# Linear attention, hand-scheduled: the first projection by weight parts, with new orders of roundings, loads, the last query piece and the first low parts

## The chip, the cores and the metric

One Trainium2 chip with 8 cores, in two dies of four. Every core runs the same program on its own copy of the data; no core waits for another. The metric is device microseconds of the slowest core. A core has TensorE (PE; its weight loads are shown apart as PEld), VectorE (DVE), ScalarE (ACT), GpSimd (POOL) and SyncE (SP), which issues the loads. Each engine takes its own list of instructions strictly in order, and semaphores tie the lists together.

## The reference, cut to what matters

A linear-attention layer, a feed-forward layer, a latent-attention layer and the feed-forward layer again, each on normalised rows and added back to x. Only the first layer is touched:

```python
Q = jax.nn.relu(proj(wq)) / SCALE
K = jax.nn.relu(proj(wk)) / SCALE
V = proj(wv)
U = jax.nn.silu(proj(wu))
KV = jnp.einsum('bhld,bhle->bhde', K, V)
O = jnp.einsum('bhld,bhde->bhle', Q, KV)
O = _srms_norm(O, SRMS_SCALE) * U
O = O.transpose(0, 2, 1, 3).reshape(B, L, D)
return jnp.einsum('bld,ed->ble', O, wo)
```

x has 1024 rows of 256 per batch, with 16 heads of 16.

## The kernel before, in words

The 1024 rows are eight tiles of 128 (`TPB`), in two halves of four (`HALF`). The first layer is `linear_attention`. Its work is laid out as five hand-written lists, one for each engine; nothing reorders them, so what stands ahead of an instruction on its engine delays it, whether or not it needs the result.

Products are made in three terms: a value is rounded to a high part (`_hi`), and the rest is the low part (`_lo`); hi by hi, lo by hi and hi by lo are summed in PSUM. The columns of the weights are the parts K, U, V, Q and O.

**The opening.** SP loads x tile 0, x tile 1, then the weight parts K, U, V, then the other x tiles (`load_x`), then Q and O, then the feed-forward weights. DVE takes statistics of each x tile (`x_statistics`), POOL turns them into an inverse deviation, DVE normalises (`x_normalise`), PE transposes the tile (`turn_xn`), ACT rounds it (`turned_hi`), and DVE makes its low part (`turned_lo`). ACT rounds the weight parts (`weights_hi`); DVE makes the low parts of K and U, POOL that of V (`weights_lo`). `project(t)` is 12 matmuls in three passes: each pass has two of 512 columns for K and U together and two of 256 for V, 1536 columns in all. Its first pass for tile 0 waits for K and U together, then for V. In the loop over t, ACT copies K and U out (L486, L487), and after tile 0 it waits for the loads of Q and O and rounds them (L492). PE goes `project(t)`, the turns of the next tile, `sum_kv(t - 1)`. At t = 3, 4 and 6 ACT also rounds feed-forward weights; the one at t = 6 waits for a product that POOL makes when the down weights have landed (L333).

**The end of the stage.** PE makes four query pieces, `queries(0)` to `queries(3)` (six matmuls of 512 columns, L547), which ACT copies out (`query_out`, L506). `attend(t)` (L608) multiplies the queries of tile t by the summed K and V; tiles 0 to 3 need pieces 0 and 1, tiles 4 to 7 also pieces 2 and 3. For each tile ACT squares the result (`squares`, L513), and DVE runs `gated(t)`: a multiply (L399) and a sum over heads (L401). When a half is summed, ACT takes a square root (`lengths`, L518) and DVE inverts it (`invert_lengths`, L408 and L410); POOL scales the half's tiles with it (L330), PE turns them (`turn_o`, L617), ACT rounds (`output_hi`, L474), DVE makes the low part (`output_lo`, L414), and `project_out` (L630) multiplies by O. DVE then adds to x (L420) and takes the next layer's statistics (L151, L158), and normalises (L174). The feed-forward layer begins when all engines are through; its first PE work is the turn at L947.

Of the kernel before, what the change touches and what calls it, by code (L numbers as in the profile page):

```python
# [21 lines left out]
P = 128  # L22
B, S, D = 2, 1024, 256
CORES = 8
OWN_STEP = CORES // B
KD = D // P
TPB = S // P
HALF = TPB // 2
# [151 lines left out]
def linear_attention(L):  # L180
    nc, ins = L.nc, L.ins
    with ExitStack() as ctx:
# [69 lines left out]
        def _(sp):  # L252
# [8 lines left out]
            load_x(0)  # L261
            load_x(1)
            for part, name, loaded in zip((K, U, V), ("wk_t", "wu_t", "wv_t"), kuv_loaded):
                sp.dma_start(w_raw[:, :, part], kd(name)).then_inc(loaded, 16)
            for i in range(2, len(groups)):
                load_x(i)
# [82 lines left out]
        def _(dve):  # L349
# [17 lines left out]

            x_statistics(0)
            x_statistics(1)
            x_normalise(0)  # L370
            x_normalise(1)
            weights_lo(1, K)
            turned_lo(0)
            weights_lo(2, U)
            turned_lo(1)
# [46 lines left out]
            for t in halves[0]:  # L422
                gated(t)
            invert_lengths(0)
            for t in halves[1]:
                gated(t)
            output_lo(0)
            output_lo(1)
            invert_lengths(1)
# [24 lines left out]
        def _(act):  # L454
# [15 lines left out]
            def output_hi(t):  # L470
                act.wait_ge(ot_done, t + 1)
                if t >= 2:
# [3 lines left out]
                                     ).then_inc(ot_hi_done, 1)  # L476

            weights_hi(K, kuv_loaded[0])
            weights_hi(U, kuv_loaded[1])
            turned_hi(0)  # L480
            weights_hi(V, kuv_loaded[2])
            for t in range(TPB):
# [5 lines left out]

                if t == 0:
                    act.wait_ge(qo_loaded, 16 * 2)  # L490
                    for part in (Q, O):
                        nc.scalar.activation(w_hi[:, :, part], w_raw[:, :, part], ACT.Copy).then_inc(w_hi_done, 1)  # L492
# [30 lines left out]
            for t in halves[0]:  # L523
                squares(t)
                if t == 3:
                    query_out(3)
# [16 lines left out]
        def _(pe):  # L543
# [19 lines left out]
            def project(t):  # L563
                pe.wait_ge(xt_hi_done, t + 1)
                if t >= 2:
                    pe.wait_ge(u_copied, t - 1)
                    pe.wait_ge(v_copied, t - 1)
                at = slice(t * P, (t + 1) * P)
                for n, (x, w) in enumerate(((xt_hi, w_hi), (xt_lo, w_hi), (xt_hi, w_lo))):
                    if n == 1:  # L570
                        pe.wait_ge(xt_lo_done, t + 1)
                    for dst, part in ((ku_b[t % 2], KU), (v_b[t % 2][:, 0:D], V)):
                        if n == 0 and t == 0:
                            pe.wait_ge(w_hi_done, 2 if part is KU else 3)
                        if n == 2 and t == 0:
                            pe.wait_ge(*((ku_lo_done, 2) if part is KU else (w_lo_done, 1)))
                        for kk in range(KD):
                            mm = nc.tensor.matmul(dst, x[:, kk, at], w[:, kk, part], start=(n == 0 and kk == 0),
                                                  stop=(n == 2 and kk == KD - 1))
                mm.then_inc(kuv_done, 1)  # L580

# [53 lines left out]
            for t in range(TPB):  # L635

                if t != 1 and t + 1 < TPB:
                    turn_xn(t + 1)
                project(t)
                if t == 1:  # L640
                    turn_xn(t + 1)
                if t >= 1:
                    sum_kv(t - 1)
# [9 lines left out]
            for t in halves[0]:  # L653
                attend(t)
                if t == 3:
                    queries(3)
# [1182 lines left out]
```

## Time and profile before

| | us |
|---|---|
| median of 3 runs | 227.71 (227.23 to 227.75) |
| the profiled execution | 227.97 |
| span of its slowest core (core 6, the one on the page; core 7 has the same) | 226.2 |
| spans of the eight cores | 225.0 to 226.2 |
| what lies outside the span | 1.8 |
| PE, DVE, ACT, POOL busy, share of the span | 93%, 69%, 57%, 41% |

A busy share is a mean over stages with different limits, so the stage that the change touches, the first 54 us, is read on its own in the timeline. Times there run from the core's first instruction. In brackets stands how long the engine sat idle before an instruction and what released it.

### The profile page before, as it was taken

The page shows a single profiled execution, that of the slowest core. Times are in us where ns is not written, and L with a number is a line of the kernel's source. Part 1 is how long each engine was busy: PE and PEld are TensorE (multiplying, and loading weights), DVE is VectorE, ACT ScalarE, POOL GpSimd, SP SyncE. Part 2 cuts the span into 40 slices and gives each one's busy share as a digit, 9 for nine tenths or more (in the row PEclk, how much of TensorE's full clock was granted, in tenths as well). Part 3 has the DMA queues.
Part 4 walks back from the last instruction along what each step waited for, and adds up shares of the span by engine and source line. Part 5 has one row for each costly group of instructions (what it writes and reads, how often), then busy time and mean ns, then how long its engine had stood idle before and what let it go on. Part 6 is the DMA issues. An engine that isn't in the chain of part 4 may idle for free.

```text
span 226.2 us, 4888 instructions; the slowest of 8 cores (225.0 to 226.2 us)
## 1 busy us (share of the span) xinstructions
PE 210.1 (93%) x1787; PEld 180.8 (80%) x1787; DVE 156.7 (69%) x393; ACT 128.6 (57%) x270; POOL 91.9 (41%) x157
## 2 busy tenths in 40 slices
PE   6769999888999999999999988999999999799994
PEld 6559988686888988887788666888888987699893
DVE  3655321896578365667879679999999999674453
ACT  2532766635534333344375379899899898643351
POOL 4417399443020000900465636775766745102000
PEclk9997999999999999999999999999999999999998
DMA  6979695001993000000000014959969799500001
GB/s 140 271 205 198 122 212 122 2 4 32 313 269 131 0 0 3 0 1 0 4 0 0 3 44 100 135 120 148 91 149 143 83 145 141 116 4 0 3 0 46
DMA packets 54776, 19.80 MB, mean 88 GB/s; under 512 B 44384, under 2 KB 54752, under 8 KB 54752
## 3 DMA queue, kind: packets, MB, share of 16 engines
q1 hardware_dynamic: 54752, 19.49, 44.6%
q8 instruction: 14, 0.23, 0.5%
q14 instruction: 10, 0.08, 0.1%
HBM read 11.36 MB, written 0.26 MB: 51 GB/s over the span
## 4 chain that ended last, share of the span: by engine, by line
DVE 24%; PE 18%; issue 5%; DMA 2%; POOL 1%; ACT 1%; DVEq 0%; POOLq 0%
DVE wide L1387 7%; DVE pair L1371 5%; DVE b_half_min L1362 4%; PE pair L1096 3%; DVE b_p_lo L1379 3%; PE pair L1754 2%; DMA b_p_lo<-wide 2%; PE pair L1611 2%; PE one L759 2%; PE one L1105 2%; PE one L1694 1%; PE pair L772 1%; DVE b_neg_max L1371 1%; DVE wide L1394 1%; PE pair L1600 1%
## 5 line engine op out<-in xcount | busy, mean ns | idle before, releaser
L1660 PE MATMUL pair<-b_kq 128*128 128x512 f32 x144 | 40.3, 405 | 2.2 <-DVE wide L1387 1.8
L1660 PEld LDWEIGHTS pair<-b_kq 128*128 128x128 f32 x144 | 24.7, 189 | 6.7 <-POOL b_kq L1282 1.5
L165 POOL TENSOR_TENSOR ln_var_eps<-ln_mv,eps 128x1 f32<-128x1 f32 (+3 forms) x13 | 2.6, 199 | 57.3 <-DVE ln_mv L158 57.2
L1694 PEld LDWEIGHTS one<-b_v,b_p_hi 128*128 128x128 f16 x384 | 17.4, 98 | 5.3 <-issue 5.3
L1694 PE MATMUL one<-b_v,b_p_hi 128*128 128x64 f16 x384 | 19.1, 193 | 1.4 <-DMA b_p_lo<-wide 1.4
L1525 ACT ACTIVATE pair<-pair,b_neg_max 128x1024 f32<-128x1024 f32 x15 | 16.3, 1088 | 5.8 <-DVE b_neg_max L1371 5.8
L1694 PE MATMUL one<-b_v,b_p_lo 128*128 128x64 f16 x192 | 18.5, 193 | 0.0
L1387 DVE TENSOR_TENSOR wide<-pair,wide 128x1024 f16<-128x1024 f32 x15 | 18.3, 1220 | 0.0
L967 PE MATMUL pair<-f_xt_hi,gu_hi 128*128 128x512 f32 x44 | 17.6, 400 | 0.3 <-ACT f_xt_hi L923 0.3
L930 ACT ACTIVATE f_gate<-pair,gate_s 128x512 f32<-128x512 f32 (+1 forms) x12 | 8.3, 689 | 16.8 <-PE pair L967 16.8
L967 PE MATMUL pair<-f_xt_hi,gu_lo 128*128 128x512 f32 x44 | 17.4, 396 | 0.0
L1694 PEld LDWEIGHTS one<-b_v,b_p_lo 128*128 128x128 f16 x192 | 17.0, 98 | 0.0
L873 DVE SCALAR_TENSOR_TENSOR f_hid<-pair,up_s,f_gate 128x512 f32<-128x512 f32 (+1 forms) x12 | 9.0, 748 | 9.5 <-ACT f_gate L930 9.5
L1544 ACT ACTIVATE wide<-pair 128x1024 f16<-128x1024 f32 x15 | 15.4, 1024 | 0.0
L933 ACT ACTIVATE f_h_hi<-f_hid 128x512 fp32r<-128x512 f32 (+1 forms) x12 | 7.6, 631 | 12.8 <-DVE f_hid L873 12.8
L1371 DVE CUSTOM_DVE_ANT_0 pair<-pair,mask,b_half_min 128x512 f32<-128x512 f32 x16 | 12.1, 759 | 2.7 <-PE pair L1660 0.5
L982 PE MATMUL one<-dn_hi,f_h_hi 128*128 128x256 f32 x48 | 13.5, 287 | 0.1
L967 PE MATMUL pair<-f_xt_lo,gu_hi 128*128 128x512 f32 x44 | 13.5, 395 | 0.0
L1290 POOL TENSOR_TENSOR b_r_sum<-b_row_sum,b_minus_one 128x2 f32<-128x2 f32 x16 | 11.1, 697 | 5.6 <-ACT wide L1525 5.6
L1280 POOL CAST b_kq<-b_q_raw 128x256 fp32r<-128x256 f32 x14 | 5.6, 399 | 19.1 <-ACT b_q_raw L1511 19.1
L982 PE MATMUL one<-dn_lo,f_h_hi 128*128 128x256 f32 x48 | 13.2, 281 | 0.0
L1525 ACT ACTIVATE wide<-pair,b_neg_max 128x512 f32<-128x512 f32 (+1 forms) x17 | 12.1, 711 | 1.0 <-DVE b_neg_max L1371 1.0
(221 smaller groups left out, 625.7 us busy)
## 6 DMA issues: line engine op xcount, KB each, us to landing
wide<-in_w_proj SPq DMA_DIRECT2D x1, 2048.0 KB, 13.7
wide<-in_w_dq_nope_t SPq DMA_DIRECT2D x1, 1536.0 KB, 8.1
x_res<-in_x SPq DMA_DIRECT2D x3, 256.0 KB, 6.6
wide<-in_gate_t SPq DMA_DIRECT2D x2, 320.0 KB, 6.3
wide<-in_up_t SPq DMA_DIRECT2D x2, 320.0 KB, 4.3
wide<-in_down_t SPq DMA_DIRECT2D x1, 640.0 KB, 6.1
w_dk<-in_w_dk_nope_t SPq DMA_DIRECT2D x1, 512.0 KB, 9.6
w_dv<-in_w_dv_t SPq DMA_DIRECT2D x1, 512.0 KB, 11.3
```

The lines of the kernel that those rows point to most:

```text
L873: nc.vector.scalar_tensor_tensor(out=hid[rows, t % 2, :], in0=up[rows, :], scalar=L.up_s[rows, t:t + 1], in1=gate[rows, t % 2, :], op0=ALU ...
L930: nc.scalar.activation(gate[to, t % 2, :], g_b[t % 2][rows, :], ACT.Silu, scale=L.gate_s[rows, t:t + 1]).then_inc(gated, 1)
L967: mm = nc.tensor.matmul(dst, wt[:, kk, w], xt[:, kk, chunk(c)], start=(part == 0 and kk == 0 and n == 0), stop=(part == 1 and kk == KD - 1))
L982: mm = nc.tensor.matmul(y_of(i), h[:, t, i * P:(i + 1) * P], w[:, t, :], start=(t == 0 and n == 0 and i % 2 == 0), stop=(t == FT and n == ...
L1290: nc.gpsimd.tensor_tensor(r_sum[:, h % PT, :], row_sum[:, h % PT, :], minus_one[:, :], ALU.pow).then_inc(r_sum_done, 1)
L1362: nc.vector.tensor_reduce(half_min[:, h % 2:h % 2 + 1], s_b[1][h % 2][:, 0, :], AX_X, ALU.min).then_inc(half_min_done, 1)
L1371: nc.vector.tensor_tensor_reduce(out=s, in0=s, in1=L.mask[:, :, :].rearrange("p r n -> p (r n)"), scale=1.0, scalar=half_min[:, h % 2:h % ...
L1387: nc.vector.tensor_tensor(rows_lo[:, h % 2, :], s_b[1][h % 2].rearrange("p a n -> p (a n)"), rows_hi[:, h % 2, :], ALU.subtract).then_inc( ...
L1525: nc.scalar.activation(dst, src, ACT.Exp, scale=-1.0, bias=neg_max[:, h % 2, i:i + 1], accum_out=row_sum[:, h % PT, i:i + 1]).then_inc(exp ...
L1544: nc.scalar.activation(rows_hi[:, h % 2, :], s_b[1][h % 2].rearrange("p a n -> p (a n)"), ACT.Copy).then_inc(rows_hi_done, 1)
L1660: mm = nc.tensor.matmul(s_b[i][h % 2][:, a, :], q[:, h % 2, own], keys[:, a * CH:(a + 1) * CH], start=(n == 0), stop=(n == len(terms) - 1))
L1694: mm = nc.tensor.matmul(dst, pr[:, h % PT, first_block[i] + k, :], v16[:, k, v:v + RKV], start=(k == 0 and n == 0), stop=(k == last and n ...
```

## The change

It changes seven orders within the first layer and nothing that is computed.

- Loads: x tile 1 moves behind the weight part U.
- ACT: the rounding of tile 0 goes ahead of those of K and U; the rounding of Q and O moves from behind tile 0 to behind tile 1.
- DVE: tile 0 is normalised and its low part made first; the statistics of tile 1 come behind the low part of K, its normalising behind the low part of U.
- PE: tile 0 is projected by `project_first`: K high, U high, the low tile by K and U, K low, U low, then the turn of tile 1, then the three passes of V. Each piece waits for its own part. The turn of tile 1 was ahead of all of it.
- PE and ACT: the last query piece goes behind `attend(1)` instead of behind `attend(3)`, and its copy behind `squares(1)` instead of behind `squares(3)`.
- DVE: `gated(4)` goes ahead of the first half's inversion, and the first low part of the outputs ahead of `gated(7)`.

```diff
             load_x(0)
-            load_x(1)
             for part, name, loaded in zip((K, U, V), ("wk_t", "wu_t", "wv_t"), kuv_loaded):
                 sp.dma_start(w_raw[:, :, part], kd(name)).then_inc(loaded, 16)
+                if part is U:
+                    load_x(1)
...
             x_statistics(0)
+            x_normalise(0)
+            turned_lo(0)
+            weights_lo(1, K)
             x_statistics(1)
-            x_normalise(0)
+            weights_lo(2, U)
             x_normalise(1)
-            weights_lo(1, K)
-            turned_lo(0)
-            weights_lo(2, U)
             turned_lo(1)
...
             for t in halves[0]:
                 gated(t)
+            gated(HALF)
             invert_lengths(0)
-            for t in halves[1]:
-                gated(t)
+            gated(HALF + 1)
+            gated(HALF + 2)
             output_lo(0)
+            gated(HALF + 3)
             output_lo(1)
...
+            turned_hi(0)
             weights_hi(K, kuv_loaded[0])
             weights_hi(U, kuv_loaded[1])
-            turned_hi(0)
             weights_hi(V, kuv_loaded[2])
...
-                if t == 0:
+                if t == 1:
                     act.wait_ge(qo_loaded, 16 * 2)
...
                 squares(t)
-                if t == 3:
+                if t == 1:
                     query_out(3)
...
+            def project_first():
+
+                pe.wait_ge(xt_hi_done, 1)
+                at = slice(0, P)
+                for part in (K, U):
+                    pe.wait_ge(w_hi_done, 1 if part is K else 2)
+                    for kk in range(KD):
+                        nc.tensor.matmul(ku_b[0][:, part], xt_hi[:, kk, at], w_hi[:, kk, part],
+                                         start=(part is K and kk == 0), stop=False)
+                pe.wait_ge(xt_lo_done, 1)
+                for kk in range(KD):
+                    nc.tensor.matmul(ku_b[0], xt_lo[:, kk, at], w_hi[:, kk, KU], start=False, stop=False)
+                for part in (K, U):
+                    pe.wait_ge(ku_lo_done, 1 if part is K else 2)
+                    for kk in range(KD):
+                        nc.tensor.matmul(ku_b[0][:, part], xt_hi[:, kk, at], w_lo[:, kk, part], start=False,
+                                         stop=(part is U and kk == KD - 1))
+                turn_xn(1)
+                for n, (x, w) in enumerate(((xt_hi, w_hi), (xt_lo, w_hi), (xt_hi, w_lo))):
+                    if n != 1:
+                        pe.wait_ge(*((w_hi_done, 3) if n == 0 else (w_lo_done, 1)))
+                    for kk in range(KD):
+                        mm = nc.tensor.matmul(v_b[0][:, 0:D], x[:, kk, at], w[:, kk, V], start=(n == 0 and kk == 0),
+                                              stop=(n == 2 and kk == KD - 1))
+                mm.then_inc(kuv_done, 1)
...
             for t in halves[0]:
                 attend(t)
-                if t == 3:
+                if t == 1:
                     queries(3)
```

The order at three places. First PE in the opening, before the change: the turns of both tiles, then the three passes of tile 0.

```order
L559 MATMUL pair0<-ident,ln_xn 128x128 [waits a_ln_out]
L559 MATMUL pair0<-ident,ln_xn 128x128
L559 MATMUL pair0<-ident,ln_xn 128x128 [waits a_ln_out]
L559 MATMUL pair0<-ident,ln_xn 128x128
L578 MATMUL pair1<-w_hi,a_xt_hi 128x512 [waits a_w_hi_done,a_xt_hi_done]
L578 MATMUL pair1<-w_hi,a_xt_hi 128x512
L578 MATMUL pair2<-w_hi,a_xt_hi 128x256 [waits a_w_hi_done]
L578 MATMUL pair2<-w_hi,a_xt_hi 128x256
L578 MATMUL pair1<-w_hi,a_xt_lo 128x512 [waits a_xt_lo_done]
```

And with the change, from the same turn of tile 0 (`pair1` takes K and U, `pair2` takes V):

```order
L562 MATMUL pair0<-ident,ln_xn 128x128 [waits a_ln_out]
L562 MATMUL pair0<-ident,ln_xn 128x128
L588 MATMUL pair1<-w_hi,a_xt_hi 128x256 [waits a_w_hi_done,a_xt_hi_done]
L588 MATMUL pair1<-w_hi,a_xt_hi 128x256
L588 MATMUL pair1<-w_hi,a_xt_hi 128x256 [waits a_w_hi_done]
L588 MATMUL pair1<-w_hi,a_xt_hi 128x256
L592 MATMUL pair1<-w_hi,a_xt_lo 128x512 [waits a_xt_lo_done]
L592 MATMUL pair1<-w_hi,a_xt_lo 128x512
L596 MATMUL pair1<-w_lo,a_xt_hi 128x256 [waits a_ku_lo_done]
```

K's first product no longer stands behind U's rounding or behind the turn of tile 1, and all of V's products stand behind those of K and U.

Second, PE around the last query piece, with the change (`pair0` takes the piece, `pair1` tiles 0 and 1, `pair2` tiles 2 and 3; before, all eight matmuls of tiles 0 to 3 stood ahead of the six of the piece):

```order
L633 MATMUL pair1<-a_kv,a_q_t 128x128 [waits a_v_copied,a_q_copied,a_u_copied,a_kv_masked]
L633 MATMUL pair1<-a_kv,a_q_t 128x128 x3
L550 MATMUL pair0<-a_xt_hi,w_hi 128x512 [waits a_q_copied]
L550 MATMUL pair0<-a_xt_hi,w_lo 128x512
L550 MATMUL pair0<-a_xt_lo,w_hi 128x512
L550 MATMUL pair0<-a_xt_hi,w_hi 128x512
L550 MATMUL pair0<-a_xt_hi,w_lo 128x512
L550 MATMUL pair0<-a_xt_lo,w_hi 128x512
L633 MATMUL pair2<-a_kv,a_q_t 128x128 x4
L633 MATMUL pair1<-a_kv,a_q_t 128x128 [waits a_ou_done,a_q_copied]
```

Tiles 2 and 3 now wait behind the piece, and tile 4 comes right behind tile 3.

Third, DVE from `gated(3)` on, before the change:

```order
L399 TENSOR_TENSOR a_u<-pair2,a_u 128x256 [waits a_u_copied,a_o_squared]
L401 TENSOR_REDUCE a_ssq<-a_sq 128x16
L408 TENSOR_SCALAR a_kept<-a_length 128x64 [waits a_len_done]
L410 RECIPROCAL a_r_len<-a_kept 128x64 [waits a_len_kept]
L399 TENSOR_TENSOR a_u<-pair1,a_u 128x256 [waits a_u_copied,a_o_squared]
L401 TENSOR_REDUCE a_ssq<-a_sq 128x16
```

With the change:

```order
L400 TENSOR_TENSOR a_u<-pair2,a_u 128x256 [waits a_u_copied,a_o_squared]
L402 TENSOR_REDUCE a_ssq<-a_sq 128x16
L400 TENSOR_TENSOR a_u<-pair1,a_u 128x256 [waits a_u_copied,a_o_squared]
L402 TENSOR_REDUCE a_ssq<-a_sq 128x16
L409 TENSOR_SCALAR a_kept<-a_length 128x64 [waits a_len_done]
L411 RECIPROCAL a_r_len<-a_kept 128x64 [waits a_len_kept]
```

The inversion of the first half, which POOL's scaling waits for, now stands behind `gated(4)`.

## Rows read from the trace of the kernel before

**Rows 1.** Cores view: span and mean granted TensorE clock.

```profile
core 0: 225.0 us, clock 0.990
...
core 7: 226.2 us, clock 0.985
```

**Rows 2.** Timeline, PE on cores 0, 1 and 7: first turn of the feed-forward layer.

```profile
52.49 0.74 PE L947 MATMUL pair<-ident,ln_xn 128*128 128x128 f32 x5 [0.58 <-PEq L182]
...
52.92 1.06 PE L947 MATMUL pair<-ident,ln_xn 128*128 128x128 f32 x8 [0.58 <-PEq L182]
...
54.56 1.06 PE L947 MATMUL pair<-ident,ln_xn 128*128 128x128 f32 x8 [0.59 <-PEq L182]
```

**Rows 3.** Timeline, core 7, opening: start, duration, engine, line, operation, tiles.

```profile
8.28 0.63 ACT L462 ACTIVATE w_hi<-w_raw 128x512 fp32r<-128x512 f32 x1 [1.38 <-DMA w_raw<-in_wu_t]
...
10.57 1.28 POOL L301 TENSOR_TENSOR w_lo<-w_raw,w_hi 128x512 fp32r<-128x512 f32 x1 [4.90 <-ACT w_hi L462]
...
13.70 1.48 PE L578 MATMUL pair<-w_hi,a_xt_hi 128*128 128x512 f32 x4
14.98 1.14 PE L578 MATMUL pair<-w_hi,a_xt_lo 128*128 128x512 f32 x4
15.96 0.87 PE L578 MATMUL pair<-w_lo,a_xt_hi 128*128 128x512 f32 x4
```

**Rows 4.** Windows, core 7: length; busy PE, PEld, DVE, ACT, POOL; clock, DMA.

```profile
5.40:8.60 3.20, 0.81 (x6) 0.34 (x4) 1.10 (x2) 0.95 (x2) 0.27 (x1) 1.00 0.81 171
8.60:12.00 3.40, 2.67 (x7) 1.76 (x8) 2.18 (x7) 1.49 (x4) 1.28 (x1) 0.52 1.02 318
...
15.50:17.50 2.00, 2.00 (x16) 1.84 (x14) 0.41 (x4) 0.55 (x3) 0.90 (x2) 0.98 0.92 242
```

**Rows 5.** Timeline, core 6: the rounding of Q and O, and tile 2's projection.

```profile
14.13 1.15 ACT L492 ACTIVATE w_hi<-w_raw 128x512 fp32r<-128x512 f32 x2 [2.80 <-DMA w_raw<-in_wo_t]
...
15.60 0.96 PE L578 MATMUL pair<-w_hi,a_xt_hi 128*128 128x512 f32 x4 [2.00 <-ACT a_xt_hi L466]
```

**Rows 6.** Timeline, core 6, end of the stage, to the first low parts.

```profile
38.04 1.95 PE L608 MATMUL pair<-a_kv,a_q_t 128*128 128x128 f32 x16
...
38.73 0.78 ACT L513 ACTIVATE a_sq<-pair 128x256 f32<-128x256 f32 x2
...
39.74 0.48 PE L547 MATMUL pair<-a_xt_hi,w_hi 128*128 128x512 f32 x1
...
40.46 0.41 DVE L399 TENSOR_TENSOR a_u<-pair,a_u 128x256 f32<-128x256 f32 x1
...
41.39 0.60 ACT L506 ACTIVATE a_q_t<-pair 128x512 f32<-128x512 f32 x1 [0.37 <-PE pair L547]
...
41.90 0.26 ACT L518 ACTIVATE a_length<-a_ssq 128x64 f32<-128x64 f32 x1
...
42.04 2.05 PE L608 MATMUL pair<-a_kv,a_q_t 128*128 128x128 f32 x16 [0.69 <-ACT a_q_t L506]
...
42.41 0.55 DVE L410 RECIPROCAL a_r_len<-a_kept 128x64 f32<-128x64 f32 x1
...
43.21 0.42 DVE L399 TENSOR_TENSOR a_u<-pair,a_u 128x256 f32<-128x256 f32 x1 [0.24 <-ACT a_sq L513]
...
44.35 0.38 ACT L474 ACTIVATE a_ot_hi<-pair 128x256 fp32r<-128x256 f32 x1
...
45.85 0.74 DVE L414 TENSOR_TENSOR a_ot_lo<-pair,a_ot_hi 128x256 fp32r<-128x256 f32 x2
...
46.32 0.51 PE L630 MATMUL pair<-w_hi,a_ot_lo 128*128 128x256 f32 x2 [0.79 <-DVE a_ot_lo L414]
```

**Rows 7.** Timeline, core 6, DVE: last statistics, and the normalising that ends the stage.

```profile
51.80 0.18 DVE L158 BATCH_NORM_AGGREGATE ln_mv<-ln_stats 128x2 f32<-128x6 f32 x1
...
53.15 0.73 DVE L174 TENSOR_SCALAR ln_xn<-x_res,ln_mv,ln_rstd 128x256 f32<-128x256 f32 x2 [0.39 <-POOL ln_rstd L167]
```

**Rows 8.** Timeline, core 1, POOL: the product that ACT's rounding at t = 6 waits for.

```profile
27.54 3.50 POOL L333 TENSOR_TENSOR wide<-wide,dn_s 128x1536 f32<-128x1536 f32 x1 [4.76 <-DMA dn_s<-in_down_s]
```

More of the change, by code:

```diff
@@ L572, in project @@
                     for dst, part in ((ku_b[t % 2], KU), (v_b[t % 2][:, 0:D], V)):
[L573 to L576, printed above, removed]
                         for kk in range(KD):
@@ L635, in _ @@
             for t in range(TPB):
+                if t == 0:
+                    project_first()
+                    continue
                 if t != 1 and t + 1 < TPB:
```

## The prediction

> **What bounds the kernel now.** I read the cores view first. The time is that of the slowest core, and the cores differ: core 0 spans 225.0 us, core 7 226.2 [rows 1]. Then I looked for the place where they part. At the first turn of the feed-forward layer core 0 stands at 52.49, core 1 at 52.92 and core 7 at 54.56 [rows 2], so core 7 is 2.07 us behind core 0 there, more than the 1.2 us at the end. The first layer is where a core becomes the slowest. It has two parts that the change touches.
>
> In the opening, PE is the limit, at a low clock. On core 7 the granted clock was 1.00 (2.4 GHz) from 5.40 to 8.60 while PE was busy only 0.81 of 3.20 us. It was 0.52 in the next stretch, though PE was busy 2.67 of 3.40 us, and 0.98 again from 15.50 [rows 4]; 0.50 is the level of 1.2 GHz. A pass of `project(1)` takes 1.28 us at the low level (13.70 to 14.98) and about 0.7 at the high one (0.87 less the 0.2 by which 1.48 is longer than 1.28, the end of the last matmul) [rows 3]. `project(1)` ends at 15.96 + 0.70 = 16.66. Core 6 had another trouble: ACT waited 2.80 us for the load of O, and PE 2.00 us for the rounding of tile 2 behind it [rows 5].
>
> At the end of the stage, DVE is the limit. PE waits 0.79 us for DVE's first low part [rows 6], and from there DVE works almost without a gap to the last statistics at 51.80 and the normalising at 53.15 that closes the stage [rows 7].
>
> **The opening, step by step.** I take core 7, the last to leave the stage.
>
> Loads and ACT: x tile 1 goes two places back and arrives later, K and U up to one 0.5 us issue earlier (my estimate; the rows bound it by 0 and by the 1.38 us that ACT waited for U). V keeps its place. Tile 0's rounding runs while ACT waits for the weights, so it costs nothing; if K came before it, it would cost about 0.4.
>
> PE: K's first product runs while U is awaited. U is rounded at 8.28 + 0.63 = 8.91 [rows 3], or 8.4 with the earlier load. Behind it stand U high (512 columns), the low tile by K and U (1024), K low and U low (1024): 2560 of the 1536 columns of a pass, 1.67 x 1.28 = 2.1 us at the low clock. Then come two turns (0.4), V's first two passes (1024 columns, 0.85) and V's last (512 columns, 0.43). From 8.4 to 8.9 that ends at 12.2 to 12.7. V's low part, on POOL at 10.57 + 1.28 = 11.85 [rows 3], is ready before its turn. So `project(1)` starts at 12.5 instead of 13.70. The four matmuls more than before stream no more columns, so I count nothing for them; their weight loads run beside the matmul ahead, as PEld's busy time beside PE's shows [rows 4].
>
> DVE: tile 1's statistics now stand ahead of U's low part. If x tile 1 came where U came before, at 8.28, U's low part would be done some 1.4 us later, at 9.7, when PE is still in the high parts. Covered.
>
> The clock: I take its return where it was, at about 15.45, so 2.95 us of `project(1)` run low, 2.30 passes; 0.70 pass at 0.7 gives 15.95 against 16.66. **Gain 0.7 us.** If the clock stays low throughout, it ends at 12.7 + 3.84 = 16.54, gain 0.1. If it is high throughout, at 14.6, gain 2.0, but then core 1 is the slowest: its down product ends at 27.54 + 3.50 = 31.04 [rows 8], ACT's rounding waits for that, and the loads behind it do not come earlier. Core 1 is 1.64 us ahead of core 7 [rows 2], and the gain ends there.
>
> Q and O rounded behind tile 1: the wait of 2.80 us on core 6 then delays only tile 3's rounding. It recovers up to 2.0 us on core 6 and takes it out of the race; core 7 does not gain, since there PE was late itself. The feed-forward roundings keep their places.
>
> **The end of the stage, step by step** (core 6 [rows 6, 7]). Four `attend` take 39.74 - 38.04 = 1.70 us, 0.425 each, and six matmuls of the query piece, from 39.74; its copy starts 1.65 after its first matmul, and the next matmul may follow 1.45 after it, 0.2 before the last one's end. Four pairs of `gated` take 45.85 - 43.21 = 2.64, 0.66 each, and an inversion 42.96 - 42.16 = 0.80 from the square root's end.
>
> 1. The piece now starts at 38.04 + 0.85 = 38.89, its copy runs 40.54 to 41.14, and `attend(2)` starts at 40.34. From an attend to its squares is 38.73 - 38.04 = 0.69, so squares(2) could start at 41.03; behind the copy they start at about 41.07, and `gated(2)` 0.41 later: 41.48 against 40.46. **DVE loses 1.0 us** with nothing else in its list.
> 2. `gated(3)` and its sum follow as before, so the square root goes from 41.90 to 42.92. ACT's squares(4) stand behind it, at 42.92 + 0.26 = 43.18, though `attend(4)` starts at 41.2 instead of 42.04. So `gated(4)` starts at 43.59 against 43.21.
> 3. The inversion now stands behind `gated(4)`, a pair of 0.66 us. The inverse lengths are ready at 43.59 + 0.66 + 0.80 = 45.05 against 42.41 + 0.55 = 42.96: 2.1 later.
> 4. From there POOL, PE and ACT need 44.35 - 42.96 = 1.39 to the first rounding and 0.38 for it. The first low part can start at 46.82. DVE has done `gated(5)` and `gated(6)` by 45.05 + 1.32 = 46.37 and waits 0.45. Then `gated(7)` and the second low part end at 48.2, against 45.85 + 0.74 = 46.59.
> 5. Of the 1.6 us, 0.2 go into small gaps of DVE before 51.80. **The stage ends 1.5 us later.** Bounds: 1.2 if those gaps take more, 1.8 if PE or POOL, both late too, add waits.
>
> PE's 0.69 us wait ahead of `attend(4)` [rows 6] does go; it is covered by ACT's order, and buys nothing.
>
> **Sum.** +1.5 - 0.7 = +0.8 us on the slowest core. All cores pay the end alike, so I carry it one to one; at the ratio of rows 1 to rows 2 (1.2 of 2.07) it would be +0.5. Against the profiled execution, 227.97, that is 228.8; against the median of the runs, 227.71, which lies 0.26 lower, **228.5 us**.
>
> **Rivals.**
>
> *The clock stays low longer.* The first projection is now five groups of matmuls with waits between. On core 7 the clock fell after a stretch with little PE work [rows 4], and a thinner opening could cost the same again later. `project(1)` would end at 12.5 + 3.84 = 16.34, and with half of `project(2)` low (1.5 passes x 0.58 = 0.87) the opening loses 0.55: +2.05, 229.8 us. Against it: at the low clock each group takes twice as long, which closes most of the gaps. The Trainium skill ("TensorE: Matmul & The Clock Gate", What's actually happening) says that the throttled clock is the default and that activity releases it, and (HAM oscillation) that work in bursts with waits between is throttled again at each. By that rule this rival would be the outcome; rows 4 agree that the clock falls after a thin stretch, and no row shows the cut-up order.
>
> *The opening yields all it can.* High clock on core 7 and no stall on core 6: gain 1.6, where core 1's down weights set the end. With +1.5 that is -0.1: 227.6. For it: on core 6 PE sat idle for 2.00 us before the product of tile 2, held by one load [rows 5].
>
> *The end of the stage gains.* This ends on the other side. PE's wait of 0.69 goes, and if PE and not DVE set the end, all of it is won: -0.7 - 0.7 = -1.4, 226.3 us. It decides at the first low part: if PE comes to it after DVE, this is right. Against it: PE waited 0.79 for DVE there [rows 6].
>
> *The loads do not move as issued.* If x tile 1 comes late enough to hold U's low part, and K and U no earlier, the opening gains nothing: +1.5, 229.2.
>
> **How the numbers follow.** About 0.3% (0.68 us) is what a measurement of this kernel can tell from no change: below 227.03 is faster, above 228.39 slower. My forecast gets 45%, and its own range, 227.9 to 229.0 (opening 0.1 to 1.2, end 1.2 to 1.8, carried whole or by half), lies on both sides of that line: 27 slower, 18 the same. Low clock 18, slower. Full opening 20: 17 the same, 3 faster. Gaining end 10, faster. Late loads 7, slower. Slower 52, same 35, faster 13. The range of 227.2 to 229.6 leaves out the gaining end, the edge of the full opening, and the worse half of the low clock.
>
> **What would show it.** Right: on most cores the first projection begins with K's columns before U is rounded, and `project(1)` starts about a microsecond earlier; DVE idles about 1 us ahead of `gated(2)` and 0.5 ahead of the first low part; from the last query piece to the turn of the feed-forward layer takes 1.5 us more. Wrong: no such gap ahead of `gated(2)`; a granted clock of 0.5 past 17; or the first product of POOL's scaling no later, counted from `attend(0)`, than before.

## The result

The changed kernel takes **230.25 us** (median of 4 runs, 228.68 to 230.53) against 227.73 for the kernel before: ratio 1.0100, 95% interval 1.0065 to 1.0136. It is slower, as forecast, but by three times the amount: +2.5 us where +0.8 stood in the sum, and above the range of 227.2 to 229.6. In some executions of the comparisons below, of the kernel before too, several cores show a lower clock and the time is 14 to 24 us longer; the ratios leave these out, the medians do not.

The profiled execution took 230.37 us. These are two cores of the cores view, then the first turn of the feed-forward layer in the timeline of PE, on cores 0, 4 and 7 ([rows 1] and [rows 2] of before):

```profile
core 2: 228.6 us, clock 0.985
...
core 7: 227.7 us, clock 0.977
```

```profile
54.22 1.06 PE L975 MATMUL pair<-ident,ln_xn 128*128 128x128 f32 x8 [0.59 <-PEq L182]
...
54.32 0.84 PE L975 MATMUL pair<-ident,ln_xn 128*128 128x128 f32 x6 [0.59 <-PEq L182]
...
56.61 1.06 PE L975 MATMUL pair<-ident,ln_xn 128*128 128x128 f32 x8 [0.59 <-PEq L182]
```

Core 7 is again the last to leave the first layer, at 56.61 against 54.56: 2.05 us later. To see which half of the stage this comes from, it is cut here at `gated(0)`, the first gated product on DVE. In us, from the timeline of each core:

| core | `gated(0)` before | after | from there to the first FFN turn, before | after |
|---|---|---|---|---|
| 0 | 37.42 | 36.98 | 15.07 | 17.24 |
| 1 | 37.84 | 38.83 | 15.08 | 17.21 |
| 2 | 38.56 | 38.72 | 15.07 | 17.08 |
| 3 | 38.76 | 37.97 | 15.06 | 17.04 |
| 4 | 38.51 | 38.15 | 15.06 | 16.17 |
| 5 | 37.67 | 38.20 | 15.07 | 16.94 |
| 6 | 39.14 | 37.63 | 15.07 | 16.18 |
| 7 | 39.49 | 39.41 | 15.07 | 17.20 |

So the opening gave the slowest core 0.08 us where 0.7 was forecast, and the end of the stage costs 1.1 us on cores 4 and 6 but 1.9 to 2.2 on the other six, where 1.5 was forecast for all.

**The opening after.** Timeline of core 7, from U's products to the second tile (compare [rows 3]), by engine:

```profile
8.13 0.51 PE L588 MATMUL pair<-w_hi,a_xt_hi 128*128 128x256 f32 x2 [0.60 <-ACT w_hi L465]
...
8.94 1.34 PE L596 MATMUL pair<-w_lo,a_xt_hi 128*128 128x256 f32 x4
11.55 0.69 PE L562 MATMUL pair<-ident,ln_xn 128*128 128x128 f32 x2 [1.27 <-DVE ln_xn L174]
11.89 0.78 PE L603 MATMUL pair<-w_hi,a_xt_hi 128*128 128x256 f32 x2
...
13.32 1.48 PE L577 MATMUL pair<-w_hi,a_xt_hi 128*128 128x512 f32 x4
...
10.15 1.34 DVE L174 TENSOR_SCALAR ln_xn<-x_res,ln_mv,ln_rstd 128x256 f32<-128x256 f32 x1 [0.72 <-POOL ln_rstd L167]
...
10.09 1.26 POOL L302 TENSOR_TENSOR w_lo<-w_raw,w_hi 128x512 fp32r<-128x512 f32 x1
```

U's products begin at 8.13, as hoped, and the three groups for K and U are done by 10.3. Then PE waits 1.27 us for the normalised tile 1. That instruction on DVE took 1.34 us. On core 0, where V was rounded later, the two stand the other way round:

```profile
9.63 0.41 DVE L174 TENSOR_SCALAR ln_xn<-x_res,ln_mv,ln_rstd 128x256 f32<-128x256 f32 x1 [0.72 <-POOL ln_rstd L167]
...
9.84 1.33 POOL L302 TENSOR_TENSOR w_lo<-w_raw,w_hi 128x512 fp32r<-128x512 f32 x1 [0.25 <-ACT w_hi L465]
```

On core 0 DVE's instruction starts 0.21 us ahead of POOL's and takes 0.41 us. On the seven other cores the two start almost together and it takes 1.34 to 1.46: on six POOL's starts 0.01 to 0.07 us ahead, on core 2 DVE's starts 0.05 us ahead and is slow all the same:

```profile
9.76 1.46 DVE L174 TENSOR_SCALAR ln_xn<-x_res,ln_mv,ln_rstd 128x256 f32<-128x256 f32 x1 [0.72 <-POOL ln_rstd L167]
9.81 1.26 POOL L302 TENSOR_TENSOR w_lo<-w_raw,w_hi 128x512 fp32r<-128x512 f32 x1
```

On all seven DVE's record ends 0.14 or 0.15 us behind the end of POOL's. That POOL holds DVE up is read here from rows alone; the experiments try it.

On core 7 the clock was low over this time, as before [rows 4], and it came back later: the last window, 15.50 to 17.50, has 0.90 where it had 0.98. Windows of core 7:

```profile
8.60:12.00 3.40, 2.09 (x10) 1.41 (x8) 2.13 (x5) 0.63 (x1) 2.33 (x3) 0.57 0.94 281
12.00:15.50 3.50, 3.50 (x15) 3.11 (x14) 1.98 (x9) 1.04 (x3) 0.90 (x2) 0.50 1.05 301
15.50:17.50 2.00, 2.00 (x16) 1.87 (x14) 1.37 (x8) 0.49 (x2) 0.50 (x2) 0.90 0.97 261
```

**The end after.** Timeline of core 7, DVE and PE (compare [rows 6], which are core 6's: there `gated(0)` stood at 39.14, here at 39.41):

```profile
41.68 0.42 DVE L400 TENSOR_TENSOR a_u<-pair,a_u 128x256 f32<-128x256 f32 x1 [0.86 <-ACT a_sq L516]
...
43.69 0.42 DVE L400 TENSOR_TENSOR a_u<-pair,a_u 128x256 f32<-128x256 f32 x1 [0.60 <-ACT a_sq L516]
...
44.58 0.55 DVE L411 RECIPROCAL a_r_len<-a_kept 128x64 f32<-128x64 f32 x1
...
45.88 1.16 PE L642 MATMUL pair<-ident,a_u 128*128 128x128 f32 x4 [2.35 <-POOL a_u L331]
...
46.77 0.42 DVE L415 TENSOR_TENSOR a_ot_lo<-pair,a_ot_hi 128x256 fp32r<-128x256 f32 x1 [0.38 <-ACT a_ot_hi L477]
...
47.77 0.42 DVE L415 TENSOR_TENSOR a_ot_lo<-pair,a_ot_hi 128x256 fp32r<-128x256 f32 x1
```

DVE's steps are the forecast ones. What the forecast did not look at is PE: it waits 2.35 us ahead of the first output turn (`turn_o(0)`), on every core. Windows of core 7 and then of core 4 show what follows; the clock is the third number from the right:

```profile
44.00:46.00 2.00, 0.12 (x1) 0.12 (x2) 1.97 (x8) 0.38 (x1) 0.79 (x2) 1.00 0.00 0
46.00:48.00 2.00, 1.86 (x9) 1.49 (x10) 1.62 (x6) 1.16 (x4) 1.56 (x3) 0.65 0.02 4
48.00:50.00 2.00, 2.00 (x12) 2.00 (x11) 1.62 (x5) 0.53 (x2) 0.96 (x2) 0.50 0.00 0
```

```profile
44.00:46.00 2.00, 1.24 (x8) 0.88 (x9) 1.61 (x6) 0.91 (x3) 2.00 (x4) 1.00 0.00 0
46.00:48.00 2.00, 2.00 (x19) 1.97 (x17) 1.97 (x7) 0.84 (x4) 0.52 (x2) 1.00 0.02 4
```

On core 7 the granted clock falls to 0.50 (1.2 GHz) behind the wait, and the output projection, with its low parts and additions on DVE behind it, runs at half speed. Core 4 had the same wait and kept 1.00 (2.4 GHz). The six cores whose clock fell are the six that lost 1.9 to 2.2 us. Before, PE's longest wait here was 0.79 us [rows 6], and no core's clock fell.

**Behind the stage.** Core 2, the slowest of this execution, left the first layer 0.8 us ahead of core 7. It lost its place in the last stage, where PE waited for a transposing transfer:

```profile
186.82 0.22 PE L1722 MATMUL one<-b_v,b_p_hi 128*128 128x64 f16 x2 [1.49 <-DMA b_p_lo<-wide]
...
198.19 0.22 PE L1722 MATMUL one<-b_v,b_p_hi 128*128 128x64 f16 x2 [0.94 <-DMA b_p_lo<-wide]
```

Core 7 waited for none of these. Before, all eight cores waited, 1.06 to 1.76 us each. From the first FFN turn to the end of the span it is 172.8 us on core 2 and 171.1 on core 7 (171.6 before).

### The profile page after: what moved, and what is told of

It is laid out like the page before. It is cut to its first block, busy times and chain, and to the rows that moved or that the text cites. A ratio compares the mean times of both kernels' runs of the same rounds, so it can differ in the third digit from the quotient of the medians.

```text
span 228.6 us, 4896 instructions; the slowest of 8 cores (225.0 to 228.6 us)
## 1 busy us (share of the span) xinstructions
PE 210.6 (92%) x1791; PEld 182.3 (80%) x1791; DVE 158.2 (69%) x393; ACT 128.7 (56%) x270; POOL 92.1 (40%) x157
## 4 chain that ended last, share of the span: by engine, by line
DVE 21%; PE 19%; DMA 5%; issue 4%; POOL 1%; ACT 1%; DVEq 0%; POOLq 0%
DVE wide L1415 6%; DMA b_p_lo<-wide 5%; DVE pair L1399 5%; DVE b_half_min L1390 4%; PE pair L1124 3%; DVE b_p_lo L1407 3%; PE pair L1782 2%; PE one L1722 2%; PE pair L1639 2%; PE one L787 2%; PE one L1133 2%; PE pair L800 1%; PE pair L1688 1%; DVE b_neg_max L1399 1%; PE pair L1628 1%
## 5 line engine op out<-in xcount | busy, mean ns | idle before, releaser
L174 DVE TENSOR_SCALAR ln_xn<-x_res,ln_mv,ln_rstd 128x256 f32<-128x256 f32 x24 | 10.4, 474 | 4.1 <-POOL ln_rstd L167 4.0
```

The source lines that it names most:

```text
L174: L.nc.vector.tensor_scalar(L.xn[:, s, :], L.tile(t), L.mv[:, s, 0:1], L.rstd[:, s:s + 1], ALU.subtract, ALU.mult).then_inc(norm.out, 1)
```

## The experiments

Fifteen kernels, five rounds each. A ratio is to the kernel before, timed beside it; its median was 227.37 to 227.97 us in these comparisons, so the ratios compare better than the medians. "End" is the way from `gated(0)` to the first FFN turn.

**1. The opening alone.** The change, with the query piece, the inversion and the low parts put back as before.

> The first half of the change alone: loads, first projection by parts, weight roundings as in the change; query piece, inversion and low parts as before. Theory A (collision): normalising tile 1 on DVE runs beside the low part of V on POOL and takes 1.3 to 1.5 us in place of 0.41 on most cores, TensorE waits about 1.7 us for the turn of tile 1 with V's products behind it, so the slowest core reaches its first FFN turn 0 to 0.3 us earlier than before: 227.4 to 227.8 us, no difference. Theory B (as forecast): 0.7 us earlier, 227.0 us.

Measured 227.63 us, ratio 0.9995 (0.9976 to 1.0014). The normalising took 1.34 to 1.35 us on all eight cores; the end 15.04 to 15.07. So this half of the change is worth nothing as it stands. Where the products ran at full rate, most of the price is paid one tile later. On core 0 `project(1)` starts at 11.96, but DVE is then late with tile 2 too, and PE waits for it again:

```profile
14.79 0.44 PE L560 MATMUL pair<-ident,ln_xn 128*128 128x128 f32 x2 [0.55 <-DVE ln_xn L174]
```

**2. The same without the overlap.**

```diff
+            pool.wait_ge(norm.out, 2)
             weights_lo(3, V)
```

> The opening of the change alone, with POOL waiting for the normalising of tile 1 ahead of the low part of V, so that the two no longer run at once. Theory A (collision): normalising tile 1 takes 0.41 us on every core, the turn of tile 1 begins about 0.9 us earlier, the first pass of project(1) 0.7 to 0.9 us earlier than in the run without the wait, and the time is 0.6 to 0.9 us lower than that run's: 226.7 to 227.0 us. Theory C (the loss comes from the load order or the clock): the normalising is short, but the first FFN turn and the time stay within 0.2 us of the run without the wait.

Measured 226.89 us, ratio 0.9962 (0.9944 to 0.9981): as theory A said. Core 7, DVE, POOL and PE:

```profile
9.95 0.41 DVE L174 TENSOR_SCALAR ln_xn<-x_res,ln_mv,ln_rstd 128x256 f32<-128x256 f32 x1 [0.72 <-POOL ln_rstd L167]
...
10.44 1.28 POOL L302 TENSOR_TENSOR w_lo<-w_raw,w_hi 128x512 fp32r<-128x512 f32 x1 [0.53 <-DVE ln_xn L174]
...
12.11 1.33 PE L576 MATMUL pair<-w_hi,a_xt_hi 128*128 128x512 f32 x4
```

One wait on POOL, and nothing else, brings the normalising to 0.41 or 0.42 us on all eight cores. On core 7 `project(1)` starts at 12.11, against 12.98 in experiment 1, where V's products ran at the low rate. On core 6, where they ran at full rate, it starts at 11.75, little ahead of the 11.96 of core 0 in experiment 1, for PE now waits 0.28 us for V's low part; but the turn of tile 2 comes at 14.05 instead of 14.79. `gated(0)` lies at 37.66 in the mean of the cores (38.07 in experiment 1); the slowest core of this profile, core 2 at 39.30 with a low clock, gained nothing. A wait added makes the kernel faster.

**3. The end alone.** The kernel before with the changed order of the query piece (PE and ACT) and of DVE.

> The second half of the change alone: query piece behind tile 1, gated(4) ahead of the inversion, first low part ahead of gated(7); opening as before. Theory A (wait and clock): TensorE waits 2.35 us ahead of the first output turn on every core, its granted clock then falls to 0.5 for 2 to 4 us on most cores; from gated(0) to the first FFN turn it is 17.0 to 17.2 us there and 16.2 us on a core that keeps its clock, against 15.07 before: 229.5 to 229.9 us. Theory B (as forecast, no clock): 16.6 us on all cores, 229.2 us.

Measured 229.44 us, ratio 1.0080 (1.0055 to 1.0106). All cores wait 2.35 us. Cores 0 and 6 kept the clock and need 16.17 us for the end; four cores 16.91 to 17.23; and cores 3 and 5, whose clock stayed low longest, 18.30 and 18.32, which theory A had not named. On core 5 the windows read 0.77, 0.50, 0.50 and 0.52 from 44 to 52.

**4. The end alone, with PE kept busy.**

```diff
+            keep_busy(L, kv_b[0], 18)
             turn_o(0)
```

> The second half of the change alone, and 18 transposes of the identity by TensorE into a free bank, put where it waits 2.35 us ahead of the first output turn (at 0.12 us each they fill about 2.2 us of the wait). Theory A (clock): the granted clock stays at 1.0 on all cores, gated(0) to the first FFN turn is 16.1 to 16.3 us on all, and the time is 228.6 to 229.0 us, 0.9 us under the run without the transposes. Theory D (the extra 1.0 us comes from the order on ACT and DVE, and the clock is only its companion): 17.0 to 17.2 us and 229.5 to 229.9 us, as without them.

Measured 228.94 us, ratio 1.0049 (1.0025 to 1.0073). The end takes 16.16 to 16.18 us on all eight cores. Core 0, windows over the same part of the stage:

```profile
44.00:46.00 2.00, 1.62 (x15) 1.38 (x14) 1.97 (x8) 0.38 (x1) 0.80 (x2) 1.00 0.00 0
46.00:48.00 2.00, 1.86 (x14) 1.49 (x15) 1.61 (x6) 1.08 (x4) 1.55 (x3) 1.00 0.01 4
48.00:50.00 2.00, 1.81 (x15) 1.61 (x15) 1.97 (x7) 0.80 (x3) 0.97 (x2) 1.00 0.00 0
```

Products that compute nothing take the clock's part of the loss away in the trace; 1.1 us of pure order stays. Theory D falls. By the times alone (1.0080 and 1.0049) the difference would not be clear; experiments 12 to 14 make it so.

**5 to 7. The three moves at the end, one at a time,** each in the kernel before: the query piece behind tile 1 (`if t == 1` for `if t == 3`, on PE and ACT); `gated(HALF)` ahead of `invert_lengths(0)`; `output_lo(0)` ahead of `gated(TPB - 1)`.

> The kernel before with the last query piece and its copy behind tile 1, DVE's order as before. Theory A (each part of the end has its own price): gated(2) and the inversion come 0.8 to 1.0 us later, TensorE's 0.69 us wait behind the square of tile 3 goes, a wait of 1.2 to 1.9 us ahead of the first output turn takes its place; gated(4) to gated(7) start about 0.55 us later; gated(0) to the first FFN turn 15.5 to 15.8 us with the clock kept, up to 16.6 us on cores where it falls: 228.2 to 228.9 us. Rival (the piece is harmless, its 1.0 us comes back in the wait that goes): 15.07 us, 227.7 us.

> The kernel before with gated(4) ahead of the first inversion on DVE, and nothing else. Theory A: the inversion waits for the square of tile 4, the reciprocal ends 1.5 us later, the first output turn comes 1.3 us later, the low part of tile 0 1.3 us later: 16.2 to 16.5 us from gated(0) to the first FFN turn, more where the clock falls behind the longer wait of TensorE: 228.9 to 229.9 us. Rival (this order is free once the piece stands early, and costs nothing by itself): under 0.3 us.

> The kernel before with the low part of tile 0 ahead of gated(7) on DVE, and nothing else. Theory A (TensorE's 0.79 us wait ahead of the third pass of tile 0 is DVE's order): the low part starts 0.66 us earlier, the wait falls under 0.2 us, gated(0) to the first FFN turn is 14.4 to 14.6 us: 227.0 to 227.3 us. Rival (the square root behind the later gated(7) holds the high part of tile 2 and the second scaling): 15.0 to 15.3 us, 227.6 to 228.0 us.

| | ratio | end, clock kept | cores whose clock fell | end there | PE's wait ahead of `turn_o(0)` |
|---|---|---|---|---|---|
| piece alone | 1.0101 (1.0072 to 1.0130) | 15.71 to 15.73 | 4 of 8 | 16.64 to 18.15 | 1.42 |
| `gated(4)` first | 1.0109 (1.0078 to 1.0140) | 16.45 to 16.46 | 2 of 8 | 17.96 | 1.31 |
| low part first | 0.9981 (0.9961 to 1.0000) | 14.85 to 14.87 | none | none | none over 0.69 |

Without the clock, the piece costs 0.65 us, as expected from the kept clock, and `gated(4)` first 1.39. Both were slower than expected as a whole, a miss: the fall of the clock cost up to 2.4 us with the piece, where 0.9 was expected, and 1.5 with `gated(4)` first. As whole kernels they are no faster than all three moves together (1.0080). The low part gained 0.21 us, not 0.5 or more: PE's 0.79 us wait is gone, but DVE is the limit behind it, since the second reciprocal begins 7.67 us behind `gated(0)` (45.22 - 37.55, core 7) against 7.59 before (47.08 - 39.49). The three do not add up: 0.65 + 1.39 - 0.21 = 1.83 against 1.10 together. With the piece early, the square of tile 4 no longer stands behind its copy, so `gated(4)` has less to wait for (0.59 us against 1.35).

**8. A combination:** the second experiment's opening, 15 transposes of the identity in PE's waits there, and the low part first.

> The opening of the change with POOL's low part of V behind the normalising of tile 1, 15 transposes of the identity where TensorE waits in that opening (8 ahead of K's products, 4 ahead of U's, 3 ahead of the turn of tile 1), and the end of before with the low part of tile 0 ahead of gated(7). If the clock of the opening falls behind these waits: granted clock 1.0 on all cores, the slowest core's gated(0) at 37.3 to 37.8 us (38.6 to 39.3 without the transposes), its first FFN turn at 52.0 to 52.3 us, 225.2 to 225.8 us. If the transposes only delay the products: gated(0) as without them or up to 0.5 us later, 226.3 to 226.8 us by the low part alone.

Measured 226.79 us, ratio 0.9951 (0.9932 to 0.9969). This was expected at 225.2 to 225.8 if the clock decided: a miss. The clock was kept (0.997 to 1.000 on all cores over the whole span, and no pass of `project(1)` ran at the low rate), `gated(0)` lay at 36.44 to 37.26, and the last core began the FFN at 52.14, 2.4 us ahead of before. The time gained only 1.1 us: the slowest core by span, core 4, began the FFN at 51.61 and then waited 0.69 and 1.73 us for the transposing transfer of the last stage. What is won in the first layer is partly lost there.

**9 and 10. Tile 1 early.** Loads and DVE's list for tile 1 as before the change (its statistics and normalising ahead of the weights), products by parts as in the change; then the same with the additions of experiment 8.

```diff
             load_x(0)
+            load_x(1)
...
-                if part is U:
-                    load_x(1)
...
             x_statistics(0)
+            x_statistics(1)
             x_normalise(0)
+            x_normalise(1)
             turned_lo(0)
             weights_lo(1, K)
-            x_statistics(1)
             weights_lo(2, U)
-            x_normalise(1)
             turned_lo(1)
```

> The opening of the change with tile 1 of x loaded, measured and normalised ahead of the weights as in the kernel before, so that POOL's low part of V needs no wait; products by parts and roundings as in the change, end as before. Theory E (only the lateness of tile 1 hurt): TensorE's wait ahead of the turn of tile 1 goes, the low part of V starts when V is rounded; K's and U's products start up to 0.4 us later for the load put back ahead of theirs; gated(0) 0.3 to 0.7 us earlier than with the low part held back: 226.2 to 226.7 us. Rival (the loads of K and U decide the opening): gated(0) 0.3 to 0.5 us later, 227.2 to 227.6 us.

> The same opening with the 15 transposes in TensorE's waits, and the low part of tile 0 ahead of gated(7). Theory E: the first FFN turn of the slowest core 0.3 to 0.7 us earlier than in the combined kernel with the late tile 1, at 51.5 to 51.9 us; the time 0 to 0.5 us lower, 226.3 to 226.8 us, since on some core the transposing transfer of the last stage takes back 1 to 2 us. Rival (that transfer has room in this spacing): 225.5 to 226.0 us.

Measured 226.44 us, ratio 0.9937 (0.9915 to 0.9960), and 226.04 us, ratio 0.9929 (0.9904 to 0.9954). These are the fastest here; the two cannot be told apart. Tile 1's load, statistics and normalising were put back together, so which of them counts is not shown, and the gain over experiment 2 (0.9962) lies within the intervals. The first came out as theory E said by its median, and by its ratio (some 226.0 us) a little better. The second lies by its median just above its rival's range and by its ratio (some 225.8 us) in it; its slowest core reached the first FFN turn at 52.64, not at the 51.5 to 51.9 expected.

**11. Q and O behind tile 0 again,** in the kernel of experiment 2.

> The opening of the change with POOL's low part of V held back, but Q and O rounded behind tile 0 again, as in the kernel before. Theory F (the move of these roundings pays): ACT waits for the load of O ahead of the high part of tile 2, TensorE waits up to 2 us in project(2), on most cores; gated(0) 0.5 to 1.5 us later on the slowest core: 227.4 to 228.2 us. Rival (the stall falls on cores that are not last): within 0.2 us of the run with the roundings behind tile 1, 226.7 to 227.1 us.

Measured 226.48 us, ratio 0.9951 (0.9933 to 0.9969), against 0.9962 with the rounding behind tile 1. Theory F falls: on core 1 ACT waited 2.18 us for the load of O and PE 1.27 us behind it, but no difference in the time is to be seen.

**12 to 14. The whole change, repaired:** with both additions (POOL's wait of experiment 2, the 18 transposes of experiment 4), with the first alone, with the second alone.

> The whole change with its two side effects taken away: POOL's low part of V behind the normalising of tile 1, and 18 transposes in TensorE's wait ahead of the first output turn. If the account is complete (opening 0.9 us better without the collision, end 1.1 us worse by its order alone, the clock kept): gated(0) to the first FFN turn 16.17 us on all cores, 227.6 to 228.3 us, within 0.3% of the kernel before. If something else in the change costs time: 229 us or more.

> The whole change with only POOL's low part of V held behind the normalising of tile 1. If the two repairs add up as their separate prices say (0.33% and 0.31%): 0.67% above the kernel before, 229.2 us beside 227.7; gated(0) to the first FFN turn 16.2 us or, where the clock falls, 17.0 to 18.3 us. If the collision was the root of more than its 0.9 us (clock of the opening, spread of the cores): within 0.3% of the kernel before, 227.7 to 228.4 us.

> The whole change with only the 18 transposes in TensorE's wait ahead of the first output turn. If the two repairs add up: 0.69% above the kernel before, 229.3 us; gated(0) to the first FFN turn 16.17 us on all cores, normalising tile 1 1.3 to 1.5 us. If the fall of the clock at the end was the root of most of the loss: within 0.3% of the kernel before, 227.5 to 228.4 us.

| the whole change | ratio |
|---|---|
| as it is | 1.0100 (1.0065 to 1.0136) |
| without the collision | 1.0045 (1.0019 to 1.0071) |
| without the clock's fall at the end | 1.0028 (1.0007 to 1.0050) |
| without both | 0.9969 (0.9953 to 0.9985) |

Each repair is worth about the same with and without the other: the collision 0.55% and 0.59% (1.3 us), the clock 0.72% and 0.76% (1.7 us); with such intervals these differences are good to 0.3 or 0.4%. Both are larger than in the halves by themselves (0.33% and 0.31%), but not clear of these errors. Experiment 13 landed between its theories; experiment 14 (0.28%, 228.01 us) came out as its second one said, with the fall of the clock as the root of most of the loss. The whole change without its two side effects came out 0.3% faster than the kernel before; 227.6 to 228.3 us was expected, and it took 226.69. Experiment 2's ratio and the 1.1 us of order (0.48%) would give 1.001. In its profile seven of eight cores wait for no transposing transfer in the last stage; that this is the difference is argued, not shown (in experiment 14 none of the eight waits, in experiment 2 five do not).

One core of experiment 14 shows the collision from the other side. Core 1, where DVE began 0.12 us ahead of POOL:

```profile
9.31 0.41 DVE L174 TENSOR_SCALAR ln_xn<-x_res,ln_mv,ln_rstd 128x256 f32<-128x256 f32 x1 [0.72 <-POOL ln_rstd L167]
...
9.43 1.43 POOL L302 TENSOR_TENSOR w_lo<-w_raw,w_hi 128x512 fp32r<-128x512 f32 x1 [0.15 <-ACT w_hi L465]
```

DVE keeps its 0.41 us and POOL's instruction is the one that grows, from 1.26 to 1.43.

**15. The opening's transposes by themselves:** experiment 9 with the 15 transposes, the low part as before.

> The opening of the change with tile 1 measured and normalised early, and 15 transposes in TensorE's waits of that opening; end as before, with no other order of the low part. If the transposes pay by the clock: granted clock 1.0 on all cores, slowest gated(0) 37.0 to 37.8 us, 0.5 to 0.9% under the kernel before, at or under the run without them (0.63% under). If they only delay products on cores that keep their clock anyway: 0.3 to 0.5% under it.

Measured 226.79 us, ratio 0.9967 (0.9938 to 0.9996), no better than the 0.9937 without them. The clock view has 0.997 to 1.000 on all cores, and on seven of them `gated(0)` lay at 36.27 to 36.67; core 1 stood at 38.41 with 1.000. But its first products ran at the low rate:

```profile
9.64 0.78 PE L588 MATMUL pair<-w_hi,a_xt_hi 128*128 128x256 f32 x2
```

Core 0 needed 0.50 us for these two; 0.78 is what two such products of V took at 11.89 on core 7 of the changed kernel, at a granted 0.50 to 0.57. So the clock view can read 1.00 in the opening where the durations show the lower level. No run here shows a gain in the time from the opening's clock alone.

## Why the prediction was wrong

The direction was right, and so was the order of events on DVE at the end; the sum of +0.8 was not. Two steps failed, the opening and what PE's wait at the end does. By its steps:

- **Opening, PE and DVE: the first step that failed.** It let V's products follow two turns of 0.4 us, with POOL's low part "ready before its turn" and tile 1's statistics "covered". It never asked when tile 1 would be normalised, nor what ran beside it. The term of -0.7 on the slowest core was -0.08 (no difference in the time, experiment 1): the first pass of `project(1)` came 0.38 us earlier, not 1.2, which by the forecast's own reckoning is worth 0.2 (0.38 / 1.28 of a pass at 0.7); the clock, assumed to return where it was, came back later and took most of that. Without the collision it started at 12.72 at the low clock (core 2 of experiment 2), close to the forecast 12.5. [Rows 3] show POOL's instruction at 1.28 us on core 7; the trace of before has the same one at 1.61 on core 1, beside DVE's low part of U. That difference was the sign, and it was not followed. Timeline of core 1, before:

```profile
9.17 0.68 DVE L359 TENSOR_TENSOR w_lo<-w_raw,w_hi 128x512 fp32r<-128x512 f32 x1
9.39 1.61 POOL L301 TENSOR_TENSOR w_lo<-w_raw,w_hi 128x512 fp32r<-128x512 f32 x1 [4.08 <-ACT w_hi L462]
```

- The Trainium skill ("SBUF — State Buffer", SBUF: two separate sides) says that VectorE and GpSimd share one pair of ports, that a GpSimd instruction contends for it with certain VectorE ones, and that whoever starts first holds it for the whole instruction while the other waits. The trace agrees on seven cores: 0.41 us for DVE where it starts 0.21 us ahead, 1.34 to 1.40 where POOL starts ahead. On core 2 it does not show who came first: DVE's record starts 0.05 us ahead and it took 1.46.
- **Opening, Q and O:** the stall went, as said, but moving it bought nothing that can be measured (experiment 11).
- **End, steps 1 to 4: close.** Counted from `gated(0)` at 39.14 [rows 6], the forecast has `gated(2)` at +2.34, `gated(4)` at +4.45, the inverse lengths at +5.91, the first low part at +7.68, the end of the second at +9.06. Core 7 has 2.27, 4.28, 45.13 - 39.41 = 5.72, 7.36 and 48.19 - 39.41 = 8.78. DVE waits 0.86 us ahead of `gated(2)` and 0.38 ahead of the first low part, where 1 and 0.5 were named as the signs.
- **End, step 5: the second step that failed.** Order alone costs 1.10 us (cores 4 and 6; all cores of experiment 4), under the 1.5 and under its lower bound of 1.2. Where the clock falls it is 1.9 to 2.2, above the upper bound of 1.8: the clock's 0.8 to 1.1 us stood in the sum as nothing. The forecast worked out that the scaling comes 2.1 us later and that PE's attends end earlier, and did not put the two together: PE would stand idle in between.
- **The rival of the low clock** was placed in the opening. A granted clock of 0.5 past 17 us was named as what would prove the forecast wrong; it came between 44 and 47, on six of eight cores. The Trainium skill ("TensorE: Matmul & The Clock Gate", HAM oscillation), cited there, says that work in bursts with waits between is throttled again at each. At the end of the stage the trace agrees on these six cores, and not on cores 4 and 6, which waited as long.
- **Carried one to one:** no. The way behind the stage varied from 171.1 to 172.8 us between cores 7 and 2 of one execution. Core 7 alone, 2.05 us late at the stage's end, would have lost 1.5 over the span; the 2.4 are core 2's, and 1.2 of them arose behind the stage.
- **The range:** the bounds named for the opening (0.1 to 1.2) and the end (1.2 to 1.8) add up to 0 to +1.7, that is 227.7 to 229.4 us, and not to the 227.9 to 229.0 given there. The result lies outside either.

## What to carry to other kernels

Work moved beside other work is only free if the two engines do not hold each other up: look in the trace for the same instruction at two durations (here 1.28 and 1.61 us), and ask what ran beside the longer one. When a step is made later, add up how long TensorE then stands idle; its price is the wait and, where the clock falls (here on six of eight cores), products at half the clock behind it. Repairs can be as cheap as one semaphore wait or a few transposes, and a change that loses as a whole can hold a part that wins: the products by parts with the new order of roundings, tile 1 left early, are 0.6% faster than the kernel before.

## What was not expected of the hardware

- A tensor-scalar instruction of 0.41 us on DVE took 1.34 to 1.46 us when POOL's subtraction (1.26 us) started between 0.07 us ahead of it and 0.05 behind. Where DVE led by 0.12 to 0.21 us it kept its 0.41.
- The clock fell behind TensorE's waits of 1.31, 1.42 and 2.35 us, on two, four and six of eight cores of the profiled executions, and behind none of 0.79. That the wait is the cause is shown for 2.35, by filling it; for the shorter two it is argued, and with `gated(4)` first a further wait of 0.65 us followed on every core and the clock of both cores fell only behind that one. The same wait in the same program lowers the clock of one core and not of its neighbour, and the low stretch cost 0.7 to 2.4 us.
- The clock view can read 1.00 on a core whose products run at the lower level: in the kernel before, cores 2 and 4 have 1.00 throughout, and there too passes of the first projections took 1.28 us.
- The transposing transfer of the last stage holds TensorE up by 0 to 2.4 us, on other cores from kernel to kernel, and in experiment 14 on none. What decides on which stays open.
